# RK4 scan fused with a GRU: the first output half four products sooner, first-stage tanh parts half by half, and one fused term taken out

### What does this kernel compute?

```python
def cell(h, x):                      # GRU, T = 64 steps
    gi = x @ W_ih + b_ih
    gh = h @ W_hh + b_hh
    r, z = sigmoid(i_r + h_r), sigmoid(i_z + h_z)
    n = tanh(i_n + r * h_n)
    return (1 - z) * n + z * h

def _derivative(q, p, drive, coupling, bias):
    i_couple = tanh(q) @ coupling.T
    dq = q - q ** 3 / 3 - p + drive + i_couple + bias
    dp = EPSILON * (q + ALPHA - BETA * p)
    return dq, dp

def _rk4_step(q, p, drive, coupling, bias):      # DT = 0.01
    # dq1 at q, dq2 and dq3 half a step on, dq4 a whole step on
    q_next = q + DT / 6 * (dq1 + 2 * dq2 + 2 * dq3 + dq4)
    p_next = p + DT / 6 * (dp1 + 2 * dp2 + 2 * dp3 + dp4)
    return clip(q_next, -20, 20), clip(p_next, -20, 20)

x = x + gru(cond, x)
return x + rk4_scan(q0=cond, p0=cond, drive=x)
```

### What does the change do?

- In each coupling the products for output half 0 now stand ahead of the last ones with low weights for half 1: half 0 is complete after 20 products and not after 24; 12 products follow it.
- The first stage of a step has an order of its own: all products that need only input half 0 (low and high weights, both output halves, 16 of them) stand ahead of those that need half 1. VectorE makes the parts in that order: high 0, low 0, high 1, low 1.
- On VectorE the new h stands behind high part 1 of the next step's first stage and no longer at the end of the step; the clip of q stands behind high part 0; the drive e stands behind low part 1. In the fourth stage the rest is written ahead of z_sum, and z_part stands behind both sums.
- `e_own` is gone: the first stage uses the same two operations as the others (`stage_part`, `stage_rest`). For that ScalarE's square of the first stage reads the clipped q and waits for the clip, and hidden_hi behind it waits for the later h.
- TensorE takes the counts back (`th_parts` by 4, `h_parts` by 2) inside the last group of products, and not ahead of it.

```diff
--- before.py
+++ after.py
@@ -134,7 +134,6 @@
         q_out = sb("q_out", [P, KB])
         b = sb("b", [P, KB])
         b_drift, r_drift, e = sb("b_drift", [P, KB]), sb("r_drift", [P, KB]), sb("e", [P, KB])
-        e_own = sb("e_own", [P, KB])
         y = sb("y", [P, 3, KB])
         y_kappa = sb("y_kappa", [P, 2, KB])
         b_next = sb("b_next", [P, 2, KB])
@@ -173,13 +172,14 @@
         n_ready, h_minus_n_ready, z_part_ready = sem("n_ready"), sem("h_minus_n_ready"), sem("z_part_ready")
 
 
+
         th_parts, th_ready, rk_done = sem("th_parts"), pair("th_ready"), pair("rk_done")
         q_ready, q_loaded = pair("q_ready"), sem("q_loaded")
         given_ready = [None] + [sem(f"given{s}_ready") for s in (1, 2, 3)]
         sq_ready, part_ready, rest_ready = sem("sq_ready"), sem("part_ready"), sem("rest_ready")
 
-        clip_ready, e_ready, y0_ready, q_step_ready, q_step_e_ready, q_third_ready, q_sum_ready, e_own_ready = (sem(n) for n in (
-            "clip_ready", "e_ready", "y0_ready", "q_step_ready", "q_step_e_ready", "q_third_ready", "q_sum_ready", "e_own_ready"))
+        clip_ready, e_ready, y0_ready, q_step_ready, q_step_e_ready, q_third_ready, q_sum_ready = (sem(n) for n in (
+            "clip_ready", "e_ready", "y0_ready", "q_step_ready", "q_step_e_ready", "q_third_ready", "q_sum_ready"))
         y_kappa_ready = [sem("y0_kappa_ready"), sem("y1_kappa_ready")]
         b_next_ready = [sem("b1_ready"), sem("b2_ready")]
         q_out_ready = sem("q_out_ready")
@@ -300,7 +300,7 @@
                 return nc.tensor.matmul(ps[:, i * W16:(i + 1) * W16 - start], weights[:, k, w_cols:w_cols + P],
                                         v16[:, k, start:W16], start=first, stop=last, skip_group_check=True)
 
-            def coupling_blocks(w, ks, out_half, first=False, last=False):
+            def coupling_blocks(w, ks, out_half, first=False, last=False, take_back=None):
 
 
                 weights, is_hi = w
@@ -314,9 +314,12 @@
                                               th16[:, k, moving].rearrange("p (g b) -> p g b", b=B),
                                               start=first and i == 0 and k == ks[0],
                                               stop=last and i == HALF_K - 1 and k == ks[-1], skip_group_check=True)
+                    if take_back and i == 0:
+                        pe.sem_inc(*take_back)
                 return mm
 
-            def coupling():
+            def coupling(first_stage=False):
+
 
 
 
@@ -325,15 +328,23 @@
                 pe.wait_ge(th_parts, 1)
                 coupling_blocks(lo, half0, 0, first=True)
                 coupling_blocks(lo, half0, 1, first=True)
-                pe.wait_ge(th_parts, 2)
-                coupling_blocks(lo, half1, 0)
+                if first_stage:
+                    pe.wait_ge(th_parts, 2)
+                    coupling_blocks(hi, half0, 0)
+                    coupling_blocks(hi, half0, 1)
+                    pe.wait_ge(th_parts, 3)
+                    coupling_blocks(lo, half1, 0)
+                else:
+                    pe.wait_ge(th_parts, 2)
+                    coupling_blocks(lo, half1, 0)
+                    pe.wait_ge(th_parts, 3)
+                    coupling_blocks(hi, half0, 0)
+
+                pe.wait_ge(th_parts, 4)
+                coupling_blocks(hi, half1, 0, last=True, take_back=(th_parts, -4)).then_inc(rk_done[0], 1)
                 coupling_blocks(lo, half1, 1)
-                pe.wait_ge(th_parts, 3)
-                coupling_blocks(hi, half0, 0)
-                pe.wait_ge(th_parts, 4)
-                pe.sem_inc(th_parts, -4)
-                coupling_blocks(hi, half1, 0, last=True).then_inc(rk_done[0], 1)
-                coupling_blocks(hi, half0, 1)
+                if not first_stage:
+                    coupling_blocks(hi, half0, 1)
                 coupling_blocks(hi, half1, 1, last=True).then_inc(rk_done[1], 1)
 
             def gate(gate_cols, ps, done, first=False):
@@ -346,10 +357,11 @@
                         products(ps, m, (whh_lo, False), gate_cols + m * P, h16, k, m == 0 and k == 0)
                 if first:
                     pe.wait_ge(h_parts, 2)
-                    pe.sem_inc(h_parts, -2)
                 for m in range(K):
                     for k in range(K):
                         mm = products(ps, m, (whh_hi, True), gate_cols + m * P, h16, k, last=m == K - 1 and k == K - 1)
+                    if first and m == 0:
+                        pe.sem_inc(h_parts, -2)
                 mm.then_inc(done, 1)
 
             def project_block(g, k, start):
@@ -405,7 +417,7 @@
             pe.wait_ge(cpl_lo_ready, K)
             pe.wait_ge(gi_ready, M3)
             def step():
-                coupling()
+                coupling(first_stage=True)
                 gate(0, ps_rz, r_done, first=True)
                 coupling()
                 gate(2 * GATE, ps_n, n_done)
@@ -430,7 +442,8 @@
                 at = first_piece + M3
             with nc.tensor.Fori(at, T - 1):
                 step()
-            for _ in range(4):
+            coupling(first_stage=True)
+            for _ in range(3):
                 coupling()
 
         @block.scalar
@@ -476,14 +489,16 @@
                 act.wait_ge(q_ready[a], i) if i else act.wait_ge(q_loaded, 2)
                 nc.scalar.activation(ps_th[a][:, 0:HB], stage_input(s)[:, cols(a)], ACT.Tanh, scale=1 / UNIT).then_inc(th_ready[a], 1)
 
-            def square(s):
-
-                nc.scalar.activation(sq[:, :], stage_input(s), ACT.Square, scale=1 / UNIT).then_inc(sq_ready, 1)
+            def square(t, s):
+
+                if s == 0 and t > 0:
+                    act.wait_ge(clip_ready, t)
+                nc.scalar.activation(sq[:, :], q[:, s, :], ACT.Square, scale=1 / UNIT).then_inc(sq_ready, 1)
 
             def stage_begins(t, s):
                 tanh(t, s, 0)
                 tanh(t, s, 1)
-                square(s)
+                square(t, s)
 
             def times(dst, src, factor, done):
                 nc.scalar.activation(dst, src, ACT.Copy, scale=factor).then_inc(done, 1)
@@ -524,7 +539,6 @@
                     hidden_hi(u)
                     times(b_kept[:, :], b[:, :], B_KEPT, b_kept_ready)
                 if t > 0:
-                    act.wait_ge(clip_ready, t)
                     times(q_out[:, :], q[:, 0, :], 1 / UNIT, q_out_ready)
                 for g in piece_of(t - 1):
                     store_gi_low(g)
@@ -655,7 +669,7 @@
                                         op0=ALU.mult).then_inc(th_parts, 1)
 
             def tanh_lo(t, s, a):
-                dve.wait_ge(th_parts, a + 1)
+                dve.wait_ge(th_parts, 2 * a + 1 if s == 0 else a + 1)
                 fma(th16[:, blocks(a), TH_LO], by_block(ps_th[a][:, 0:HB]), TH_SCALE[s], th16[:, blocks(a), TH_HI], th_parts,
                     ALU.subtract)
 
@@ -664,20 +678,6 @@
                 dve.wait_ge(q_ready[1], 4 * t)
                 nc.vector.tensor_scalar(q[:, 0, :], q_raw[:, :], -CLAMP * UNIT, CLAMP * UNIT, op0=ALU.max, op1=ALU.min).then_inc(clip_ready, 1)
 
-            def cube(t):
-
-                dve.wait_ge(clip_ready, t) if t else dve.wait_ge(q_loaded, 1)
-                dve.wait_ge(sq_ready, 4 * t + 1)
-                nc.vector.scalar_tensor_tensor(out=part[:, :], in0=sq[:, :], scalar=CLAMP * CLAMP, in1=q[:, 0, :], op0=ALU.min,
-                                               op1=ALU.mult).then_inc(part_ready, 1)
-
-            def own_e(t):
-
-
-                if t == 0:
-                    dve.wait_ge(e_ready, 1)
-                fma(e_own[:, :], q[:, 0, :], OWN[0], e[:, :], e_own_ready)
-
             def stage_part(t, s):
 
                 dve.wait_ge(sq_ready, 4 * t + s + 1)
@@ -685,11 +685,8 @@
 
             def stage_rest(t, s):
 
-                if s == 0:
-                    dve.wait_ge(e_own_ready, t + 1)
-                else:
-                    dve.wait_ge(part_ready, 4 * t + s + 1)
-                fma(rest(), by_half(part[:, :]), -CUBE[s], by_half(e_own[:, :] if s == 0 else given[:, s, :]), rest_ready)
+                dve.wait_ge(part_ready, 4 * t + s + 1)
+                fma(rest(), by_half(part[:, :]), -CUBE[s], by_half(e[:, :] if s == 0 else given[:, s, :]), rest_ready)
 
             def stage_end(t, s, a):
                 i = 4 * t + s
@@ -744,8 +741,8 @@
                 for g in range(2 * i, 2 * i + 2) if i < K + 2 else ():
                     store_gi(g)
             tanh_hi(0, 0, 0)
+            tanh_lo(0, 0, 0)
             tanh_hi(0, 0, 1)
-            tanh_lo(0, 0, 0)
             tanh_lo(0, 0, 1)
             def split_coupling(k):
                 dve.wait_ge(cpl_hi_ready, k + 1)
@@ -773,14 +770,13 @@
 
                 if t > 0:
                     tanh_hi(t, 0, 0)
-                drive(t)
-                if t > 0:
-                    tanh_hi(t, 0, 1)
                     clip_q(t)
                     tanh_lo(t, 0, 0)
+                    tanh_hi(t, 0, 1)
```

(13 more changed lines are left out.)

### Where does the old version spend its time?

How to read it: one execution, slowest core, us unless ns; L and a number is a source line. 1 busy time by engine, 2 the same in 40 slices (tenths; PEclk the granted TensorE clock), 3 DMA queues, 4 the chain that set the end, 5 groups by cost and what they waited for, 6 DMA issues and landing times.

```text
span 465.3 us, 37487 instructions; the slowest of 8 cores (461.0 to 465.3 us)
## 1 busy us (share of the span) xinstructions
PE 413.2 (89%) x14720; PEld 399.4 (86%) x14720; DVE 419.7 (90%) x3274; ACT 300.4 (65%) x1759; POOL 290.9 (63%) x1220
## 2 busy tenths in 40 slices
PE   0738899999998988999999899999999898888985
PEld 0628898999998987999999898999999898888984
DVE  2699998999999988899999998999999999999996
ACT  3685666766666666666666666676666666666663
POOL 0106676667666765666676666667666676766763
PEclk9956999999999999999999999999999999999997
DMA  8980000000000000000000000000000000000000
GB/s 191 284 249 7 6 11 4 1 7 1 8 2 8 1 11 4 3 6 1 7 1 4 6 3 12 2 7 1 6 1 4 7 1 7 1 6 1 7 1 8
DMA packets 6423, 10.43 MB, mean 22 GB/s; under 512 B 1216, under 2 KB 3264, under 8 KB 6336
## 3 DMA queue, kind: packets, MB, share of 16 engines
q1 hardware_dynamic: 6336, 9.47, 7.3%
HBM read 8.42 MB, written 1.05 MB: 20 GB/s over the span
## 4 chain that ended last, share of the span: by engine, by line
PE 63%; DVE 18%; issue 6%; SPq 3%; DMA 3%; POOL 3%; ACT 3%; DVEq 0%; POOLq 0%
PE ps_chain L313 34%; PE ps_rz L300 14%; PE ps_n L300 10%; DMA cpl_raw<-cpl_in 3%; PE ps_gi L372 3%; DVE th L654 3%; DVE th L565 2%; DVE n_reset L569 2%; DVE q L700 2%; ACT z_tanh L468 2%; DVE z_part L569 2%; SPq L277 1%; DVE b_raw L565 1%; PE ps_gi L374 1%; SPq L283 1%
## 5 line engine op out<-in xcount | busy, mean ns | idle before, releaser
L313 PE MATMUL ps_chain<-th,cpl_lo 128*128 128x32 f16 x4096 | 144.0, 177 | 25.5 <-DVE th L654 19.1
L313 PEld LDWEIGHTS ps_chain<-th,cpl_lo 128*128 128x128 f16 x4096 | 122.2, 96 | 31.0 <-DVE th L654 23.8
L313 PE MATMUL ps_chain<-th,cpl_hi 128*128 128x40 f16 x4096 | 144.6, 180 | 2.9 <-issue 2.8
L313 PEld LDWEIGHTS ps_chain<-th,cpl_hi 128*128 128x128 f16 x4096 | 122.5, 96 | 3.6 <-issue 3.5
L477 ACT ACTIVATE ps_th<-q 128x16 f32<-128x16 f32 x384 | 63.7, 186 | 67.5 <-DVE q L700 63.3
L654 DVE TENSOR_SCALAR th<-ps_th 128x16 f16<-128x16 f32 x512 | 82.4, 174 | 1.3 <-issue 0.2
L700 DVE TENSOR_REDUCE q<-ps_chain 128x16 f32<-128x48 f32 x384 | 68.3, 204 | 16.4 <-PE ps_chain L313 7.8
L300 PE MATMUL ps_rz<-h,whh_lo 128*128 128x32 f16 x2032 | 71.4, 177 | 6.8 <-DVE gi L572 5.2
L300 PE MATMUL ps_rz<-h,whh_hi 128*128 128x40 f16 x2032 | 72.1, 180 | 0.7 <-issue 0.5
L565 DVE SCALAR_TENSOR_TENSOR th<-ps_th,th 128x16 f16<-128x16 f32 x512 | 71.7, 169 | 0.0
L300 PEld LDWEIGHTS ps_rz<-h,whh_lo 128*128 128x128 f16 x2032 | 60.7, 96 | 7.2 <-DVE gi L572 5.4
(11 more groups left out here) (99 smaller groups left out, 942.7 us busy)
## 6 DMA issues: line engine op xcount, KB each, us to landing
wih_raw<-wih_in SPq DMA_DIRECT2D x8, 384.0 KB, 9.8
whh_raw<-whh_in SPq DMA_DIRECT2D x8, 384.0 KB, 12.9
x<-x_in SPq DMA_DIRECT2D x4, 256.0 KB, 13.6
cpl_raw<-cpl_in SPq DMA_DIRECT2D x4, 256.0 KB, 15.8
out<-x SPq DMA_DIRECT2D x16, 64.0 KB, 1.6
h<-cond_in SPq DMA_DIRECT2D x1, 16.0 KB, 10.2
bih<-bih_in SPq DMA_DIRECT2D x1, 6.0 KB, 8.2
bhh<-bhh_in SPq DMA_DIRECT2D x1, 6.0 KB, 8.0
```

The costliest lines, as they stand in the source:

```text
L313: mm = nc.tensor.matmul(th_sums(out_half)[:, groups, i * B:(i + 1) * B], weights[:, k, m * P:(m + 1) * P], th16[:, k, moving].rearrange("p ...
```

### How fast was the old version?

| | before |
|---|---|
| median of 3 | 466.62 us (466.37 to 467.38) |
| profiled execution, its own time | 467.13 us |
| its span on the slowest core | 465.3 us |
| PE busy, share of the span | 413.2 us, 89% |
| DVE busy | 419.7 us, 90% |
| ACT busy | 300.4 us, 65% |
| POOL busy | 290.9 us, 63% |
| PE idle ahead of the coupling, ended by th_hi (L654) | 19.1 us in 33 waits |
| PE busy in 200 to 250 us (projection pieces in most steps) | 49.30 of 50.00 us |
| PE busy in 410 to 460 us (no projection) | 43.79 of 50.00 us |

### What did the forecast say?

TensorE was taken to bound stages 1 to 3, the ring only the gap between steps without projection. 27 x 0.07 = 1.9 us plus 0.1 net elsewhere made 2.0: 466.6 - 2.0 = 464.6 us, range 461.3 to 468.0.

### Faster or slower?

New time over old: 1.0030, so close to no change.

| | before | after |
|---|---|---|
| median | 467.16 us (10 runs, 466.37 to 468.21) | 468.53 us (10 runs, 467.65 to 469.47) |
| ratio to before | | 1.0030, 95% interval 1.0020 to 1.0041 |
| span of the profiled execution, slowest core | 465.3 us | 466.4 us |
| PE busy | 413.2 us | 417.8 us |
| DVE busy | 419.7 us | 424.1 us |

A forecast was written before the change was run, and what follows sets the result against it.

The forecast's parts named there:

- the wait between steps: Fourth coupling to next step's first, without projection: 0.10 us at most, 0.07 us taken; 27 steps give 1.9 us.
- little to win in the projection steps: In the 36 projection steps the coupling starts right behind the last projection product: at most some hundredths of a microsecond each.
- a shorter ring gains nothing there: Stages 1 to 3: products follow each other without a gap, so TensorE bounds them; no gain put there.
- the new order should keep TensorE fed: First stage: the new order of products leaves TensorE no wait, with low part 1 only just in time.
- the 0.04 us that the prediction had as a risk: First stage: low part 1, only just in time, might cost another 0.04 us in every step.
- the counts: Taking counts back inside a group of products lies where TensorE isn't waiting; no gain or cost put on it.
- The other side: Later h in ScalarE's queue: 0.1 us per projection step, plus tight low part 1; 6 us back, near 470.5; slower at 0.19.

### Why was the prediction wrong?

**The main cause.** The new h now stands ahead of the first stage's sum on VectorE, and this delays that stage by more than the change wins between the steps. In the steps without projection products the fourth coupling to the first shrank from 1,557 to 1,482 ns, but the first to the second grew from 1,655 to 1,750 ns and the second to the third from 1,604 to 1,617: 29 ns a step lost. With the new h left out of the loop and the rest of the change kept, the distance from the first to the second was 1,655 ns again and the kernel took 463.06 us against 466.34 before. In the 36 steps with projection TensorE is full between the steps, so there is almost nothing to win, and two of three such steps became 70 and 77 ns longer: 31 and 38 ns in the first stage, about 34 in the second and 14 in the third. Without the new h all three are gone (1,605, 1,604 and 1,603 ns from coupling to coupling). Some 1.7 of the 2.1 us that the steps add up to were lost there. In sum the kernel took 468.53 us where it had taken 467.16, a ratio of 1.0030 (1.0020 to 1.0041).

**Right: the wait between steps.** The prediction read that the sum of half 0 waits for its products, that four fewer give 0.10 us at most, and took 0.07 us after what VectorE gives back. Measured were 0.075 us; the sum moved from 0.86 to 0.79 us after the fourth coupling. Of the 100 ns, 27 were lost in the fourth coupling (52 ns between two products in place of 25, just where the count is taken back), and not, as it said, on VectorE.

**Right: little to win in the projection steps.** It put some hundredths of a microsecond on each. From the fourth coupling to the first the medians are 8 ns down on average (1,564 from 1,572 ns, 1,558 from 1,570 and 1,979 from 1,983 in the three kinds of these steps).

**Wrong, and the step that failed: the first stage was put at nothing on VectorE.** The prediction said that through stages 1 to 3 TensorE bounds the products "and a shorter ring gains nothing there" (the ring is coupling, sum, tanh, high part, next coupling). That is true of a shorter ring, but the change made the ring of the first stage longer, and it had almost no room. Before, the first coupling and its gate kept TensorE busy for 853 + 801 = 1,654 ns. The ring would have let the next coupling begin at 936 + 694 = 1,630 ns: the sum began 936 ns after the coupling, and 694 ns (1,750 - 1,056) lie between the sum and the next coupling where the ring sets it. So 25 ns were free. The prediction named the operation that leaves (e_own) and gave VectorE's new h no price in this stage; it did not add up VectorE's stretch from high part 0 to the first stage's sum. That stretch holds ten operations before and after, but went from 1,168 to 1,289 ns, and the sum from 0.94 to 1.06 us after the coupling. Of these 120 ns 25 fell into the free time and 95 were lost, more than the 75 that were won.

**Wrong: "the new order should keep TensorE fed".** The first coupling took 903 ns to the gate, not 853, since low part 1 came late behind the new h (850 ns without it). But that cost nothing in the steps without projection: when it was made to take 940 ns, by taking the counts back ahead of the group, the second coupling still began 1,750 ns after the first. Had the sum not been late, the 50 ns would have been paid (903 + 801 = 1,704 ns), near the 0.04 us that the prediction had as a risk. It does cost without the half-by-half order of the parts: the kernel before with only the products reordered took 953 ns for it and 470.32 us against 466.34.

**Neutral, as it said, but for one place: the counts.** Taking them back inside the group saves 37 of 64 ns in the fourth stage (1,520 to 1,482 ns), where low part 1 is ready only 0.08 us ahead of its product (0.32 and 0.40 us after the coupling); the other 27 are the ones named above.

**The other side: partly right.** The strongest case against it named the later h, and priced it in ScalarE's queue, at 0.1 us in each of the 36 projection steps. In the first stage that queue held almost nothing: the tanh began 34 ns after the end of the sum, as before, and 42 in two of three projection steps. There the late h acted on VectorE: e needs it, the rest needs e, and the sum needs the rest. That the sum came no sooner (1.05 us) with the low part of h moved behind it shows that this chain, and not the number of operations alone, ends last. In the second stage of two of three projection steps the queue did hold the tanh, 200 ns after the sum's end in place of 34, but through GpSimd: `q_third` stands ahead of the tanh and waits for GpSimd's `q_step_e`, which comes later as GpSimd waits for e. This cost about 34 ns a step, and it was gone without the new h.

**Why an operation of 0.19 us cost 0.1 us although another had gone.** Beside the new h GpSimd runs y = q - b. There the new h took 0.26 us; with y moved away it took 0.18, the write of the rest 0.20 in place of 0.25, and the sum came 85 ns sooner. The new h reads z_part and n_gate and GpSimd's y reads q and b, all in SBUF. The Trainium skill, "SBUF — State Buffer", section "Who interferes with whom", says that a VectorE instruction with two SBUF inputs contends with a GpSimd instruction that reads SBUF. By that rule the two contend, and the traces agree: 0.26 us with y beside it and 0.18 without. Moving y was no cure, since the kernel then took 475.74 us against 466.53: GpSimd's later results held ScalarE's tanh, by 88 ns in the first stage and by more in the second, where the distance went from 1,617 to 1,837 ns. And with z_part and the new h at their old places, the rest of the change kept, the kernel took 467.51 us against 466.42, for then they held the coupling between the steps (1,599 ns).

**What stays open.** The 13 ns of the second stage without projection stay without the new h too. In the traces the second coupling then starts out of a wait, and its second product comes 39 ns after the first, not 25; in the kernels whose second coupling follows the gate without a wait the distance is 1,603 or 1,604 ns. That `q_third` holds the tanh in the projection steps is read from the traces, and no run moved it. In steps 16 to 18 and 32 to 34 the third to the fourth coupling went from 1,608 to 1,650 ns and stayed at 1,639 without the new h; why was not followed up. Nor was an order tried in which the new h meets neither y nor the head of the ring and GpSimd is not made late.

### What carries over to other kernels?

When a ring bounds one stage and an engine bounds the next, the stages bounded by the engine have a slack, and it must be read before work is moved there: compare the time at which the engine is free with the time at which the ring comes back. Here they were 1.65 and 1.63 us, so all but 25 ns of what was moved out of the one wait was paid in the other. Follow the data of the moved operation (h, e, rest, sum, and e again into GpSimd), not only its place in the queue, and look at what the neighbouring engine does at its new place.

### What did the runs show of the hardware?

- A VectorE operation on 128x32 float32 with two SBUF inputs (the new h) took 0.26 us beside a GpSimd subtraction with two SBUF inputs and 0.18 us alone, and the operation behind it started 0.19 and 0.11 us after it. The write of the rest took 0.25 us where GpSimd's `given_base` had begun 0.06 us ahead of it, and 0.20 us where that had begun 0.12 us ahead (the kernel before) or had not begun.
- Products of one block follow each other every 25 ns, but behind a wait that really held TensorE the second comes 39 ns after the first. A wait with a count taken back right behind it went with 89 ns between two products of the fourth stage, where the last part had come 0.32 us after the coupling, and with the count two products further on it was 52 ns at the count. In the second and third stage, where that part had come by 0.24 to 0.26 us, neither showed.
